# One copy ahead of the router's picks, and half a small matrix product behind two transposes: a reordering in a decoder layer

## The chip, the cores and the metric

The kernel runs on one core of a Trainium2 chip. A core has five engines with instruction queues of their own: TensorE (PE, with its weight loads as PEld), VectorE (DVE), ScalarE (ACT), GpSimd (POOL) and SyncE (SP, which issues most DMAs). Each takes its queue strictly in order, and they wait for each other by semaphores. The metric is the device time of the whole program in microseconds (us); lower is better.

## The reference

The input is 16 sequences (batches) of 256 rows of width 256. One decoder layer is computed: a retention block, a cross attention to 256 context rows of width 512, and a feed-forward block with 8 experts, of which each row uses two.

```python
x = x + retention(layernorm(x))            # 8 heads, decay mask instead of softmax, gated, normed per head
x = x + cross_attention(ctx, layernorm(x)) # 8 heads of 32, softmax over 256 masked context rows
x = x + experts(layernorm(x))

def experts(t):                            # t: the normed rows
    logits = silu(t @ rw1 + rb1) @ rw2 + rb2      # the router: 256 -> 256 -> 8
    vals, idx = top_k(logits, 2)
    w = softmax(logits masked to the two chosen)
    eh = silu(einsum('td,edh->teh', t, ew1) + eb1)
    eo = einsum('teh,ehd->ted', eh, ew2) + eb2
    return t + einsum('te,ted->td', w, eo)
```

## The kernel before

The program has two phases. The first computes retention, cross attention and the router for all batches; the second runs the experts over 72 tiles of 128 sorted rows. The change is in the first phase only.

The first phase is a software pipeline by hand. In `turn(i, r, x, z)` each engine's queue interleaves three batches: retention (`r_...`) of batch i, cross attention (`x_...`) of batch j = i - 1, and the router (`z_...`) of batch k = i - 2. There is a `turn` for each engine, and the order of its lines is the order of that engine's queue. Turn 1 has no router part, turns 2 to 14 are a hardware loop, turn 15 is written out with all three parts, turn 16 has no retention part (and the conversions of the experts' weights, `low_weights` and `high_weights`, fall into it), and the last router part follows alone.

Matrix products leave their results in eight PSUM banks. The r items go round three banks, the x items round four, the z items share one. A product waits until the item that had its bank before has been read: `r_free`, `x_free`, `z_free`. For retention item n that is item n - 3. Of the items that matter here: `R_V[1]` is item 7, and is read by ACT (`r_v`, written to `vc`); the scores of the eight heads are items 8 to 15, and DVE reads them (`r_decay`, written to `R`). So the scores of head 2 (item 10) wait for ACT's copy of item 7, and those of heads 3 to 5 wait for DVE's `r_decay` of heads 0 to 2.

What the change touches:

- `z_r1(k, g)` on PE is one half (output columns of group g) of the router's first layer for batch k: `t3T` times `w_r1`, into the z bank. The profile splits each fp32 matmul call in two, so a half is four MATMUL records `psum<-t3T,w_r`, both halves eight.
- `r_scores(i, R_TRIOS[n])` on PE are the retention scores of heads (0, 1, 2), (3, 4, 5) and (6, 7), records `psum<-qT,kT`. Around them PE transposes the softmax weights of batch j, `x_probs(j, t, r)` (records `psum<-ident,pr`), four groups for each half t of the rows.
- On DVE, `x_probs(j, 1, 1)` and `x_probs(j, 1, 3)` copy transposed weights from PSUM to `pT` (L1092; ACT copies groups 0 and 2). PE's `x_u` (records `psum<-pT,v`), the product of weights and values, needs all four groups of both halves.
- `z_pick` on DVE is the router's one-hot rows, weights and ids (12 small instructions, L1168 to L1181); PE's `z_rank` waits for `pick`. `x_rinv` is the reciprocal of the softmax sums in two parts (3 small instructions, L1097 to L1102); PE's transposes of `ri_parts` wait for it, and ACT copies them as `riT`.
- `r_z(i, 1)` on DVE (L1028) multiplies the retention output of the upper heads into `gate`; `r_rb` on PE reuses its bank, much later in the turn. `z_slots` (L1187 to L1198) computes the rows' slots, and `r_norm1b` the normed rows of the next batch.

Of the kernel before, what the change touches and what calls it, by code (L numbers as in the profile page):

```python
# [65 lines left out]
def build(nc, x, ctxT, maskrow, maskcol, wqkT, wvT, wgT, wpT, decay, wsT, bsk, bsv, wtT, bt, woT, bo,  # L66
# [11 lines left out]
    with ctx:  # L78
# [283 lines left out]
        def r_read(b, n):  # L362

            return r_by[R_ITEMS[n]], (b + 1) * r_all[R_ITEMS[n]] + R_ITEMS[:n + 1].count(R_ITEMS[n])
# [170 lines left out]
        def _(pe):  # L535
# [63 lines left out]
            def r_scores(b, trio):  # L599

                if 0 in trio:
                    pe.wait_ge(*r_read(b, R_KT))
                for h in trio:
                    pe.wait_ge(*r_free(b, R_S[h]))
                for block, (s0, t0, c0, c1) in enumerate(((0, 0, 0, T), (P, P, T, SC))):
                    for n, (a, w) in enumerate(PAIRS):
                        for h in trio:
                            g, r = h // HPG, DH * (h % HPG)
                            last = mm(rbank(R_S[h])[:, c0:c1], kT[r:r + DH, a, g, s0:s0 + P], qT[r:r + DH, w, g, t0:T],
                                      n == 0, n == 2)  # L610
                            if block == 1 and n == 2:
                                filled("r", last)
# [90 lines left out]
            def x_probs(b, t, r):  # L703

                n = X_P[t] + r
                pe.wait_ge(*x_read(b, X_S[t][r]))
                pe.wait_ge(*x_free(b, n))
                for s in range(TPB):
                    for g in range(KD):
                        last = nc.tensor.transpose(xbank(n)[:, (s * KD + g) * P:(s * KD + g + 1) * P],  # L710
                                                   pr[:, g * HPG + r, s * P:(s + 1) * P], ident[:])
                filled("x", last)
# [45 lines left out]
            def z_r1(b, g):  # L758
                if g == 0:
                    pe.wait_ge(*z_read(b, Z_T3))  # L760
                    pe.wait_ge(*z_free(b, Z_R1))
                for k in range(KD):
                    last = mm(zbank[:, g * T:(g + 1) * T], w_r1[:, k, g * P:(g + 1) * P], t3T[:, k, :],
                              k == 0, k == KD - 1)
                if g == KD - 1:
                    filled("z", last)
# [21 lines left out]
            def turn(i, r, x, z):  # L788

                j, k = i - 1, i - 2  # L790
                if r: r_xt(i)
                if x: x_y(j)
                if z: z_t3(k)
                if r: r_qk(i)
                if r: r_g(i, 0, 0)
                if r: r_g(i, 0, 1)
                if x: x_t2(j)
                if r: r_v(i, 0, 0)
                if r: r_v(i, 0, 1)
                if x: x_q(j)  # L800
                if x: x_v(j, 1)
                if r: r_qkt(i)
                if x: x_scores(j, 0)
                if r: r_v(i, 1, 0)
                if r: r_v(i, 1, 1)
                if z: z_r1(k, 0)
                if z: z_r1(k, 1)
                if r: r_scores(i, R_TRIOS[0])
                if x: x_probs(j, 0, 0)
                if x: x_probs(j, 0, 1)  # L810
                if r: r_scores(i, R_TRIOS[1])
                if x: x_probs(j, 0, 2)
                if x: x_probs(j, 0, 3)
                if r: r_scores(i, R_TRIOS[2])
                if x: x_scores(j, 1)
                if r: x_k(i)
                if r: r_out(i, 0)
                if z: z_lg(k)
                if r: r_g(i, 1, 0)
                if r: r_g(i, 1, 1)  # L820
                if x: x_probs(j, 1, 0)
                if x: x_probs(j, 1, 1)
                if r: r_out(i, 1)
                if x: x_probs(j, 1, 2)
                if x: x_probs(j, 1, 3)
                if z: z_rank(k)
                if r: r_var(i)
                if x: x_u(j)
                if x: x_rb(j)
                if r: x_v(i, 0)  # L830
                elif x: pe.drain().then_inc(x_filled, 1)
                if x: x_out(j, 0)
                if r: r_rb(i)
                if x: x_out(j, 1)
# [123 lines left out]
        def _(dve):  # L958
# [54 lines left out]
            def r_gate(b, n):  # L1013
                dve.wait_ge(th_g, 2 * b + n + 1)
                V.scalar_tensor_tensor(gate[:, 2 * n:2 * n + 2, :].rearrange("p a s -> p (a s)"),
                                       gate[:, 2 * n:2 * n + 2, :].rearrange("p a s -> p (a s)"), 1.0,
                                       rbank(R_G[n]), ALU.add, ALU.mult).then_inc(r_by_dve, 1)
# [71 lines left out]
            def x_probs(b, t, r):  # L1089
                n = X_P[t] + r  # L1090
                dve.wait_ge(x_filled, x_item(b, n))
                V.tensor_copy(pT[:, :, r::HPG, t * P:(t + 1) * P],  # L1092
                              xbank(n).rearrange("p (s g t) -> p s g t", s=TPB, g=KD)).then_inc(x_by_dve, 1)
# [48 lines left out]
            def z_r1(b):  # L1142

                dve.wait_ge(*z_read(b, Z_R1))
                V.scalar_tensor_tensor(r1[:].rearrange("p g t -> p (g t)"), r1th[:].rearrange("p g t -> p (g t)"), 1.0,
                                       r1[:].rearrange("p g t -> p (g t)"), ALU.add, ALU.mult).then_inc(r1_s, 1)
# [17 lines left out]
            def z_pick(b):  # L1164
                dve.wait_ge(topf_s, b + 1)
                for t in range(TPB):
                    for k in range(TOPK):
                        V.tensor_scalar(oh[:, t, k, :], iota8[:], topf[:, t, k:k + 1], None, ALU.is_equal  # L1168
                                        ).then_inc(oh_s, 1)
                dve.wait_ge(oh_s, TPB * TOPK * (b + 1))  # L1170
                V.tensor_tensor(pick[:], oh[:, :, 0, :], oh[:, :, 1, :], ALU.add).then_inc(pick_s, 1)
                dve.wait_ge(e2_s, b + 1)
                V.tensor_scalar(den[:], e2[:], 1.0, None, ALU.add).then_inc(den_s, 1)
                dve.wait_ge(den_s, b + 1)
                V.reciprocal(wt[:, :, 0], den[:]).then_inc(wt_s, 1)
                dve.wait_ge(wt_s, 2 * b + 1)
                V.tensor_tensor(wt[:, :, 1], wt[:, :, 0], e2[:], ALU.mult).then_inc(wt_s, 1)
                dve.wait_ge(wt_s, 2 * (b + 1))
                V.tensor_copy(xn3[:, :, C_ID], ids[:, tiles(b)])
                V.tensor_copy(xn3[:, :, C_W:C_W + TOPK], wt[:])  # L1180
                V.tensor_copy(xn3[:, :, C_E], topf[:, :, 0])  # L1181
# [26 lines left out]
            def turn(i, r, x, z):  # L1208
                j, k = i - 1, i - 2
                more = not isinstance(i, int) or i < B - 1  # L1210
                last = x and not r
                if r: r_low(i)
                if x: x_x1(j)
                if r: r_rotate(i, (0,))
                if x: x_norm2(j)
                if r: r_rotate(i, (1,))
                if x: low_t2(j)
                if z: z_sum(k)
                if r: r_gate(i, 0)
                if x: x_q(j)  # L1220
                if x: low_q(j)
                if last: low_weights(0, 1)
                if r: r_low_qk(i)
                if x: x_max(j, 0, range(4))
                if x: x_values(j)
                if r: r_decay(i, R_TRIOS[0])
                if x: x_probs(j, 0, 1)
                if r: r_decay(i, R_TRIOS[1])
                if x: x_probs(j, 0, 3)
                if r: r_decay(i, R_TRIOS[2])  # L1230
                if x: x_max(j, 1, range(4))
                if z: z_r1(k)
                if r: x_k(i)
                if more: r_norm1a(i + 1)
                if z: z_route(k)
                if r: r_z(i, 0)
                if r: r_gate(i, 1)
                if z: z_pick(k)
                if x: x_rinv(j)
                if x: x_probs(j, 1, 1)  # L1240
                if r: r_z(i, 1)
                if x: x_probs(j, 1, 3)
                if z: z_slots(k)
                if last: low_weights(1, 3)
                if more: r_norm1b(i + 1)
                if x: x_u(j)
                if last: low_weights(3, 7)
                if r: r_y(i)
                if x: x_x2(j)
                if x: x_norm3(j)  # L1250
# [653 lines left out]
```

## Time and profile before

| | |
|---|---|
| time, median of 3 runs | 1158.11 us (1155.27 to 1161.88) |
| time of the profiled execution | 1160.17 us |
| span of the profiled execution (first to last instruction) | 1158.1 us |
| PE busy | 1017.9 us, 88% of the span |
| DVE busy | 798.6 us, 69% |
| ACT busy | 575.9 us, 50% |
| POOL busy | 360.1 us, 31% |
| mean granted TensorE clock | 0.955 of full speed |

The profiled execution is 2.06 us above the median of the runs, and its span is 2.07 us shorter than its own time. Busy shares are means over both phases. Turn 1 begins near 60 us, turn 15 ends near 776 us, turn 16 near 826 us, and the experts run from about 859 us to the end. In a row of the trace, the first column is the start in us from the span's start, the second the length of the group in us, then engine, line, operation, the tiles written and read, and the count; in brackets is the idle time of that engine just ahead of it and what ended it.

### The profile page before, as it was taken

The page shows a single profiled execution, that of the slowest core. Times are in us where ns is not written, and L with a number is a line of the kernel's source. Part 1 is how long each engine was busy: PE and PEld are TensorE (multiplying, and loading weights), DVE is VectorE, ACT ScalarE, POOL GpSimd, SP SyncE. Part 2 cuts the span into 40 slices and gives each one's busy share as a digit, 9 for nine tenths or more (in the row PEclk, how much of TensorE's full clock was granted, in tenths as well). Part 3 has the DMA queues.
Part 4 walks back from the last instruction along what each step waited for, and adds up shares of the span by engine and source line. Part 5 has one row for each costly group of instructions (what it writes and reads, how often), then busy time and mean ns, then how long its engine had stood idle before and what let it go on. Part 6 is the DMA issues. An engine that isn't in the chain of part 4 may idle for free.

```text
span 1158.1 us, 28579 instructions
## 1 busy us (share of the span) xinstructions
PE 1017.9 (88%) x8480; PEld 868.6 (75%) x8481; DVE 798.6 (69%) x2148; ACT 575.9 (50%) x1416; POOL 360.1 (31%) x322
## 2 busy tenths in 40 slices
PE   4589999999999999999999999996439999999993
PEld 3478877778777777777787777875329999999993
DVE  5667878878788787787877878775855444444441
ACT  3244646446465464654645546556414444444441
POOL 1021232332432324323143241330413434434342
PEclk9789999999999999999999999997659999999997
DMA  6110110101101011010110101117124444444442
GB/s 196 65 33 1 42 51 24 44 18 41 58 19 41 18 41 59 18 41 18 41 59 18 41 18 41 51 64 266 29 75 65 69 68 70 67 72 68 70 65 28
DMA packets 46253, 62.94 MB, mean 54 GB/s; under 512 B 7936, under 2 KB 38672, under 8 KB 46096
## 3 DMA queue, kind: packets, MB, share of 16 engines
q1 hardware_dynamic: 31632, 44.01, 12.2%
q0 software_dynamic: 14016, 18.01, 9.6%
q10 hardware_dynamic: 576, 0.53, 0.2%
q8 instruction: 17, 0.28, 0.1%
q14 instruction: 12, 0.10, 0.0%
HBM read 39.01 MB, written 23.48 MB: 54 GB/s over the span
## 4 chain that ended last, share of the span: by engine, by line
PE 61%; DVE 23%; issue 8%; ACT 3%; DMA 3%; POOL 2%; DVEq 1%; SPq 0%; POOLq 0%; ACTq 0%
PE psum L537 55%; DVE R L1022 3%; PE psum L900 3%; DVE xn L974 3%; DVE stats L965 2%; DVE pT L1092 2%; PE psum L881 1%; DMA out<-yo,yi 1%; PE psum L554 1%; DVE xn L1066 1%; POOL rstd L1718 1%; DVE xc L1129 1%; DVE xb L1046 1%; DVE rot_a L998 1%; DVE oh L1168 1%
## 5 line engine op out<-in xcount | busy, mean ns | idle before, releaser
L1798 POOL DMA_INDIRECT out<-yo,yi x72 | 111.5, 1549 | 188.8 <-DMA out<-yo,yi 149.7
L1521 ACT ACTIVATE pr<-psum,nmx 128x256 f32<-128x256 f32 x256 | 118.0, 486 | 48.3 <-DVE nmx L1080 48.3
L537 PE MATMUL psum<-w,xT 128*128 x432 | 120.4, 415 | 0.4 <-DVE xT L1391 0.4
L537 PE MATMUL psum<-w,hT 128*128 x864 | 120.0, 288 | 0.3 <-issue 0.2
L1751 POOL DMA_INDIRECT slot_in<-xn,posu x64 | 67.0, 1047 | 170.2 <-DVE posu L1198 155.6
L537 PEld LDWEIGHTS psum<-w,hT 128*128 128x128 f32 x864 | 106.8, 189 | 0.7 <-issue 0.7
L1396 DVE TENSOR_TENSOR hT<-psum,hT 128x512 fp32r<-128x512 f32 x72 | 49.8, 692 | 77.2 <-ACT hT L1674 77.2
L1674 ACT ACTIVATE hT<-psum 128x512 fp32r<-128x512 f32 x72 | 43.1, 599 | 93.3 <-PE psum L900 93.3
L537 PEld LDWEIGHTS psum<-w,xT 128*128 128x128 f32 x432 | 77.3, 192 | 14.3 <-issue 0.8
L1728 POOL TENSOR_TENSOR ctx_l<-ctx_raw,ctx_h 128x1024 fp32r<-128x1024 f32 x16 | 38.1, 2382 | 160.2 <-ACT ctx_h L1507 160.2
L1080 DVE TENSOR_REDUCE nmx<-psum 128x2 f32<-128x512 f32 x128 | 79.6, 686 | 8.7 <-PE psum L537 7.5
L1022 DVE TENSOR_TENSOR R<-psum,DM 128x384 f32<-128x384 f32 x128 | 64.0, 552 | 22.5 <-PE psum L537 22.5
L1391 DVE TENSOR_TENSOR xT<-psum,xT 128x256 fp32r<-128x256 f32 x72 | 30.6, 425 | 67.5 <-ACT xT L1664 67.4
L1716 POOL TENSOR_SCALAR veps<-mv 128x2 f32<-128x2 f32 x48 | 10.5, 219 | 211.6 <-DVE mv L969 203.2
L710 PE MATMUL psum<-ident,pr 128*128 128x128 f32 x512 | 70.9, 282 | 1.4 <-ACT pr L1521 1.4
L537 PE MATMUL psum<-qT,kT 32*128 32x256 f32 (+1 forms) x768 | 44.8, 286 | 24.0 <-DVE R L1022 17.4
L537 PEld LDWEIGHTS psum<-qT,kT 32*128 32x128 f32 x768 | 38.2, 189 | 36.7 <-DVE R L1022 26.1
L710 PEld LDWEIGHTS psum<-ident,pr 128*128 128x128 f32 x512 | 57.2, 143 | 7.1 <-issue 2.6
L537 PE MATMUL psum<-w_p,gate 128*128 128x256 f32 x256 | 60.1, 389 | 0.2 <-DVE gate L1039 0.2
L554 PE MATMUL psum<-ident,xn 128*128 128x128 f32 x192 | 32.4, 294 | 31.5 <-DVE xn L974 31.5
L1664 ACT ACTIVATE xT<-psum 128x256 fp32r<-128x256 f32 x72 | 27.7, 385 | 64.6 <-PE psum L881 64.6
L537 PE MATMUL psum<-w_vc,xnT 128*128 128x512 f32 x192 | 53.9, 417 | 4.7 <-DVE w_vc L1268 4.7
(212 smaller groups left out, 2632.6 us busy)
## 6 DMA issues: line engine op xcount, KB each, us to landing
xt<-slot_in SPq DMA_DIRECT2D x72, 130.0 KB, 2.1
ctx_raw<-in_ctxT SPq DMA_DIRECT2D x16, 512.0 KB, 3.4
w<-in_ew SPq DMA_DIRECT2D x16, 512.0 KB, 6.4
xa<-in_x SPq DMA_DIRECT2D x16, 256.0 KB, 3.7
out<-xc SPq DMA_DIRECT2D x16, 256.0 KB, 2.1
mrow<-in_maskrow SPq DMA_DIRECT2D x16, 128.0 KB, 3.6
out<-yo,yi POOLq DMA_INDIRECT x72
pr<-in_wsT SPq DMA_DIRECT2D x1, 1024.0 KB, 9.9
```

What stands on the lines that cost most here:

```text
L537: return nc.tensor.matmul(o, l, r, start=first, stop=last)
L554: last = nc.tensor.transpose(bank[:, c * T + t * P:c * T + (t + 1) * P], src[:, t, c * P:(c + 1) * P], ident[:])
L710: last = nc.tensor.transpose(xbank(n)[:, (s * KD + g) * P:(s * KD + g + 1) * P], pr[:, g * HPG + r, s * P:(s + 1) * P], ident[:])
L900: last = nc.tensor.transpose(psum[:, 4 + slot, k * P:(k + 1) * P], hid[:, slot, k * P:(k + 1) * P], ident[:])
L1022: V.tensor_tensor(R[:, h, :], rbank(R_S[h])[:, 0:SC], DM[:, h, :], ALU.mult).then_inc(r_by_dve, 1)
L1080: V.tensor_reduce(nmx[:, t, r::HPG], xbank(n).rearrange("p (g s) -> p g s", g=KD), AX.X, ALU.max, negate=True).then_inc(nmx_s, 1)
L1396: V.tensor_tensor(hT[:, slot, 1, :], psum[:, 4 + slot, :], hT[:, slot, 0, :].bitcast(f32), ALU.subtract).then_inc(hT_lo, 1)
L1521: ins = A.activation(pr[:, h, :], xbank(n)[:, g * T:(g + 1) * T], ACT.Exp, bias=nmx[:, t, h:h + 1], accum_out=rsum[:, t, h:h + 1])
L1674: A.activation(hT[:, slot, 0, :], psum[:, 4 + slot, :], ACT.Copy).then_inc(hT_hi, 1)
L1728: G.tensor_tensor(ctx_l[:].rearrange("p c s -> p (c s)"), ctx_raw[:].rearrange("p c s -> p (c s)"), ctx_h[:].rearrange("p c s -> p (c s)") ...
L1751: G.indirect_dma_start(slot_in[:, :], bass.IndirectOffsetOnAxis(ap=posu[:, t, k:k + 1], axis=0), xn3[:, t, :], None).then_inc(scattered, 16)
L1798: G.indirect_dma_start(out[:, :], bass.IndirectOffsetOnAxis(ap=yi[:, k:k + 1], axis=0), yo[:, k, :], None, compute_op=ALU.add).then_inc(ad ...
```

## The change

Two edits of order. Nothing is added or left out.

```diff
 # PE's turn
                 if r: r_v(i, 1, 0)
                 if r: r_v(i, 1, 1)
                 if z: z_r1(k, 0)
-                if z: z_r1(k, 1)
                 if r: r_scores(i, R_TRIOS[0])
                 if x: x_probs(j, 0, 0)
                 if x: x_probs(j, 0, 1)
+                if z: z_r1(k, 1)
                 if r: r_scores(i, R_TRIOS[1])
                 if x: x_probs(j, 0, 2)
                 if x: x_probs(j, 0, 3)
 # DVE's turn
                 if z: z_route(k)
                 if r: r_z(i, 0)
                 if r: r_gate(i, 1)
+                if x: x_probs(j, 1, 1)
                 if z: z_pick(k)
                 if x: x_rinv(j)
-                if x: x_probs(j, 1, 1)
+                if x: x_probs(j, 1, 3)
                 if r: r_z(i, 1)
-                if x: x_probs(j, 1, 3)
                 if z: z_slots(k)
```

PE's queue in turn 15, around the first two groups of retention scores (`qT,kT`); `x4` and `x2` count matmul calls of the router's first layer, and `ident,pr` x8 are two groups of transposed weights:

```order
 L537 MATMUL psum<-w_vc,xnT 128x512 x6
-L537 MATMUL psum<-t3T,w_r 128x256 x4
+L537 MATMUL psum<-t3T,w_r 128x256 x2
 L537 MATMUL psum<-qT,kT 128x256 x9
 L537 MATMUL psum<-qT,kT 128x128 x9
 L710 MATMUL psum<-ident,pr 128x128 x8
+L537 MATMUL psum<-t3T,w_r 128x256 x2
 L537 MATMUL psum<-qT,kT 128x256 x9
 L537 MATMUL psum<-qT,kT 128x128 x9
```

Half of the router's first layer now stands behind the first scores and the two transposed groups, directly ahead of the second scores. The loop and, without scores, turn 16 are changed alike.

DVE's queue in turn 15, from the gate of the upper heads (L1015) to the slots (L1187):

```order
 L1028 TENSOR_TENSOR gate<-psum,gate 128x512
 L1015 SCALAR_TENSOR_TENSOR gate<-gate,psum 128x512
+L1092 COPY pT<-psum 128x4x128
 L1168 TENSOR_SCALAR oh<-iota,topf 128x8 x4
 L1171 TENSOR_TENSOR pick<-oh 128x16
...
 L1092 COPY pT<-psum 128x4x128
 L1028 TENSOR_TENSOR gate<-psum,gate 128x512
-L1092 COPY pT<-psum 128x4x128
 L1187 TENSOR_TENSOR row<-psum,run 128x16
 L1190 TENSOR_TENSOR run<-psum,run 128x8
```

One of the two copies to `pT` now stands ahead of the picks, and the other ahead of the second L1028 instead of behind it. The work between L1015 and L1187 is the same.

## Rows read from the trace of the kernel before

**Rows 1.** Windows: one turn; busy us of each engine, then granted clock, DMA share, GB/s

```profile
490.40:538.20 47.80, 44.65 (x416) 37.45 (x415) 38.62 (x99) 26.14 (x69) 15.11 (x16) 1.00 0.10 36
```

**Rows 2.** PE's waits, 120 to 790 us: us in total, times, longest

```profile
PE psum L537 <- DVE pT L1092: 18.1, 28, 1.1
PE psum L537 <- DVE R L1022: 7.7, 14, 0.6
```

**Rows 3.** Timeline of PE, end of turn 10

```profile
524.58 1.03 PE L710 MATMUL psum<-ident,pr 128*128 128x128 f32 x8
527.05 1.09 PE L710 MATMUL psum<-ident,pr 128*128 128x128 f32 x8
528.75 0.39 PE L718 MATMUL psum<-ident,ri_parts 128*16 128x128 f32 x2
530.27 1.97 PE L537 MATMUL psum<-pT,v 128*32 128x256 f32 x32 [1.14 <-DVE pT L1092]
```

**Rows 4.** Timeline of DVE, the same stretch

```profile
526.02 0.62 DVE L1168 TENSOR_SCALAR oh<-iota,topf 128x8 f32<-128x8 f32 x4
...
527.67 0.25 DVE L1097 RECIPROCAL rinv<-rsum 128x16 f32<-128x16 f32 x1
...
528.16 0.17 DVE L1102 TENSOR_TENSOR ri_parts<-rinv,ri_parts 128x16 fp32r<-128x16 f32 x1
528.26 0.69 DVE L1092 COPY pT<-psum 128x512 f32<-128x512 f32 x1
528.87 0.68 DVE L1028 TENSOR_TENSOR gate<-psum,gate 128x512 f32<-128x512 f32 x1
529.46 0.68 DVE L1092 COPY pT<-psum 128x512 f32<-128x512 f32 x1
```

**Rows 5.** Timeline of ACT, the same stretch

```profile
530.86 0.47 ACT L1487 ACTIVATE vc<-psum,eps 128x256 f32<-128x256 f32 x1
532.32 0.60 ACT L1449 ACTIVATE xn<-psum 128x512 f32<-128x512 f32 x1 [0.99 <-PE psum L537]
```

**Rows 6.** Timeline of PE, the router's first layer and the first scores

```profile
509.05 1.89 PE L537 MATMUL psum<-t3T,w_r 128*128 128x256 f32 x8
510.87 0.91 PE L537 MATMUL psum<-qT,kT 32*128 32x256 f32 x18
511.71 1.09 PE L710 MATMUL psum<-ident,pr 128*128 128x128 f32 x8
513.35 0.91 PE L537 MATMUL psum<-qT,kT 32*128 32x256 f32 x18 [0.55 <-DVE R L1022]
```

**Rows 7.** Timeline, the weight loads of the first scores

```profile
510.87 0.77 PEld L537 LDWEIGHTS psum<-qT,kT 32*128 32x128 f32 x18 [0.33 <-ACT vc L1449]
```

**Rows 8.** Timeline of ACT and DVE, the same stretch

```profile
510.18 0.61 ACT L1449 ACTIVATE vc<-psum 128x512 f32<-128x512 f32 x1
511.81 1.49 DVE L1022 TENSOR_TENSOR R<-psum,DM 128x384 f32<-128x384 f32 x3 [0.89 <-PE psum L537]
```

**Rows 9.** Timeline of turn 1, which has no router part

```profile
81.29 0.61 ACT L1449 ACTIVATE vc<-psum 128x512 f32<-128x512 f32 x1
...
82.05 0.91 PE L537 MATMUL psum<-qT,kT 32*128 32x256 f32 x18 [1.85 <-ACT vc L1449]
```

**Rows 10.** Timeline of turn 16, which has no retention part

```profile
798.36 0.63 PE L710 MATMUL psum<-ident,pr 128*128 128x128 f32 x4 [0.29 <-ACT pr L1521]
...
799.28 0.63 PE L710 MATMUL psum<-ident,pr 128*128 128x128 f32 x4 [0.28 <-ACT pr L1521]
...
806.87 3.65 PE L710 MATMUL psum<-ident,pr 128*128 128x128 f32 x16
...
808.39 0.63 DVE L1168 TENSOR_SCALAR oh<-iota,topf 128x8 f32<-128x8 f32 x4
...
810.53 1.28 DVE L1092 COPY pT<-psum 128x512 f32<-128x512 f32 x2
...
811.91 3.64 PE L537 MATMUL psum<-pT,v 128*32 128x256 f32 x32 [0.65 <-DVE pT L1092]
```

## The prediction

> **What bounds the kernel now.** I began with the windows, one turn at a time. The turns of the loop are alike to a hundredth: 47.80 us, of which PE is busy for 44.65 us at full clock, DVE for 38.62 us [rows 1]. So the first phase is bound by PE, and a turn can get shorter only by the 3.15 us in which PE stands still. The view of PE's waits says where. In the 14 turns that hold all three parts it waits for DVE's copies to `pT` and for DVE's `R` [rows 2]. The timeline of one turn places them: 1.14 us ahead of `x_u` [rows 3] and 0.55 us ahead of the second scores [rows 6]. 14 times 0.55 is 7.7, the total of the view. Each edit aims at one of these waits. The question is whether what PE does next can really start sooner.
>
> **Part A, DVE's order.** Before, the picks start at 526.02, `x_rinv` at 527.67 and the first copy to `pT` at 528.26, `r_z` at 528.87, the second copy at 529.46, done at 530.14 [rows 4]. PE starts `x_u` at 530.27, 0.13 us later [rows 3]. From start to start the picks cost 1.65 us, `x_rinv` 0.59, a copy 0.61, `r_z` 0.59.
>
> After, from the same 526.02: copy (its transposes are through at 524.58 + 1.03 = 525.61, so it finds its input ready [rows 3]), picks from 526.63, `x_rinv` from 528.28, second copy from 528.87 (input there at 527.05 + 1.09 = 528.14), done at 529.55. That is 0.59 us sooner, the price of the one `r_z` that no longer stands ahead. PE's `x_u` can start at 529.68.
>
> Does something else hold `x_u`? `pick` comes 0.61 us later: done by about 527.5, while PE reaches its product after 527.05 + 8 transposes, near 528.0; hidden by half a microsecond. `ri_parts` comes at 528.16 + 0.17 + 0.61 = 528.94, and PE stands at its transposes from 528.75 [rows 3, 4]: they start at about 529.05 and end at 529.44, still before 529.68. Behind them ACT has `riT`, a table load and the logarithm; the logarithm started at 530.86 and moves to 531.15 at most, ending at 531.6. ACT's next, the copy of `x_u`'s result, began at 532.32 because PE ended then [rows 5]; it moves to 531.73. So the cover is thin there (about 0.1 us), but holds. `r_z` itself ends at 530.15 instead of 529.55, and PE wants its bank only some 5 us later; `z_slots` and all that follow it on DVE keep their time, because the sum of work ahead of them is the same. Part A: -0.59 us in each of 14 turns, -8.3 us.
>
> **Part B, half of the router's first layer.** Both halves take 510.87 - 509.05 = 1.82 us from start to start, a half 0.87 to 0.91 [rows 6]. If only PE counted, the scores of heads 0 to 2 would start 0.9 us earlier, DVE would be through with `R` 0.9 us earlier (it waited 0.89 us for them [rows 8]), and the wait of 0.55 us ahead of the second scores would be gone.
>
> But the first scores can't start earlier. They need the bank that ACT empties with `vc`, from 510.18 to 510.79 [rows 8]; the weight loads of these scores start at 510.87 after a wait of 0.33 us for exactly that [rows 7]. Without any router work ahead, in turn 1, PE waited 1.85 us for ACT's `vc` and started 0.76 us after ACT had started it [rows 9]; in the loop that is 0.69 us [rows 6, 8]. ACT's copy hangs on the exponentials ahead of it in ACT's queue, and these on DVE's maxima, which nothing here moves. So the first scores stay at 510.87 (at worst 510.94), and in place of the moved half PE idles 0.9 us.
>
> The Trainium skill ("Perfetto Trace Analysis", section "DVE / Act Engine Instruction") says that such an instruction's end in the profile is where it pushes its semaphore, and that others see it only after that. The trace agrees: 0.08 us from the end of `vc` to the scores. By this rule part B gains nothing at the first scores; by PE's own row, which shows no wait there, it would gain 0.55 us a turn.
>
> From there: scores 0.84 us, two groups of transposes (8 in 1.03 us, about 0.97 from start to start), half of the router layer 0.87 to 0.91, so the second scores start at 510.87 + 2.68 to 2.72 = 513.55 to 513.59 instead of 513.35. DVE's `R` is done at 511.81 + 1.49 = 513.30 as before and no longer the last to come. The wait of 0.55 goes, work of 0.9 comes in, and the rest is +0.22 us (0.15 to 0.31 with the two latencies of `vc`). Behind it `R` of heads 3 to 5, the copies, the second maxima all follow the scores without slack. Part B: +0.22 us in 14 turns, +3.1 us.
>
> **The ends.** Turn 1 has only part A, and there little to gain: estimate -0.1 us. Turn 16 loses on both. Its half of the router layer (0.9 us) falls between groups of transposes that wait only 0.29 and 0.28 us for ACT; what comes out behind them is 0.35 to 0.6 us late. Its copy that now leads waits for transposes at half speed: 16 of them took 3.65 us from 806.87, so the first eight are through at about 808.65, while the picks had started at 808.39. The copies then end about 0.28 us later than 811.81 [rows 10]. The chain of work that ended last runs through both places. Together +0.8 us (0 to 0.9).
>
> **The sum.** -8.3 + 3.1 - 0.1 + 0.8 = -4.5 us. On the profiled execution that is 1160.2 to 1155.7, on the median of the runs 1158.1 to **1153.6 us**, 0.39% faster. A measurement of this kernel tells about 0.5% (5.8 us) from no change, so this counts as the same.
>
> **The rivals.**
>
> - *The first scores do move* (chance 0.08). If PE's own end of the router layer is what starts them, part B gives -0.55 us: 14 x (-1.14) + 0.7 = -15.3 us, 1143 us. For it: the scores start with no idle time of PE. Against it: the weight loads' wait and turn 1.
> - *Part B costs nothing* (0.17). If the moved half lies in the old wait almost whole, or later slack takes the 0.22 us back, there remains 14 x (-0.59) + 0.7 = -7.6 us, 1150.5 us. For it: the 0.55 us hide most of it. Against: the second scores lead to DVE's `R` and back to PE without a gap.
> - *Slower: ACT's logarithm becomes the last to come* (0.07). In part A the riT chain has 0.1 us of cover. If the transposes of `ri_parts` are later than worked out, each 0.1 us beyond that cover comes off the gain; from 0.47 us on (0.1 of cover and the turn's net of 0.37) a turn gains nothing, and with the full 0.59 us lost the sum is 3.1 + 0.8 = +3.9 us, 1162 us. Against it: DVE runs these small instructions back to back.
> - *Slower: the clock* (0.03). PE gets a new idle gap of 0.9 us in each turn. If its clock fell to the lower level (1.2 GHz) for the stretch behind, work would double: 8 transposes take 1.03 us at the upper level [rows 3] and 16 took 3.65 at the lower [rows 10], 0.8 us more for each eight, some 2 us a turn, +28 us, 1186 us. Against it: a turn already holds a gap of 1.14 us and is granted 1.00 throughout [rows 1, 3]. The Trainium skill ("TensorE: Matmul & The Clock Gate", "The HAM clock gate") says that an idle PE falls back to half speed and busy work releases it; by that rule more idle time is a risk, and here the total idle time goes down.
>
> My forecast itself has 0.65. With it goes +-2 us for the parts' bounds and the scatter of the runs (1155.3 to 1161.9), so its own range is 1150.5 to 1157. The range over the cases takes in the free part B and the lost part A, and leaves out the first rival and the clock: 1148.5 to 1160. Faster by over 0.5% means below 1152.3: all of the first rival, most of the second, and a small part of the forecast's scatter, 0.30. Slower by over 0.5% needs above 1163.9: the clock, and little of the third, 0.05. The same: 0.65.
>
> **What would show it.** A: PE's wait ahead of `x_u` is 0.5 to 0.6 us instead of 1.14, and ACT's copy of its result still waits for PE. B: PE waits about 0.9 us for ACT's `vc` ahead of the first scores, and not at all for `R` ahead of the second, which start 2.7 us after the first (2.48 before). A turn takes 47.4 us. I'd be wrong if the first scores moved relative to `vc`, if the 0.22 us did not reach the end of the turn, or if DVE's shifted copy met a wait that the order before had hidden.

## The result, and the profile after

| | before | changed |
|---|---|---|
| time, median of 20 runs each | 1157.28 us (1153.82 to 1161.88) | 1154.09 us (1150.07 to 1157.38) |
| profiled execution, span | 1158.1 us | 1153.2 us |
| its own time | 1160.17 us | 1155.26 us |
| mean granted TensorE clock | 0.955 | 0.952 |

The ratio to the kernel before is 0.9975, 95% interval 0.9963 to 0.9987: faster by 2.9 us (1.5 to 4.3), where 4.5 us were forecast. By the prediction's bound of 0.5% that counts as the same. The ratios here and below compare fast runs alone: one execution of the kernel before, of 2060.34 us, was in a slow state and is left out.

One turn of the loop in the profile after, as windows (columns as in [rows 1]):

```profile
441.83:489.27 47.44, 44.74 (x416) 37.34 (x415) 38.63 (x99) 26.16 (x69) 15.22 (x16) 1.00 0.11 36
```

It is 0.36 us shorter than the turn of [rows 1], with the same work on each engine and full clock. Over turns 2 to 14 the mean (from the start of one product of `w_p` and `gate` to the next) went from 47.84 to 47.48 us: 13 turns gave 4.7 us.

PE's waits after, 120 to 785 us (us in total, times, longest), which answer to [rows 2]:

```profile
PE psum L537 <- ACT vc L1449: 10.9, 14, 1.0
...
PE psum L537 <- DVE pT L1092: 5.3, 27, 0.2
PE psum L718 <- DVE ri_parts L1102: 3.2, 13, 0.3
...
PE psum L537 <- DVE R L1022: 0.2, 1, 0.2
```

The wait for `R` is gone and one for ACT's `vc` stands in its place, larger. The wait for `pT` is down from 18.1 to 5.3 us, with 3.2 us of a new one for `ri_parts` beside it. The timeline of PE from the router's first layer to the second scores answers to [rows 6]:

```profile
507.93 1.02 PE L537 MATMUL psum<-t3T,w_r 128*128 128x256 f32 x4
509.72 0.91 PE L537 MATMUL psum<-qT,kT 32*128 32x256 f32 x18 [0.76 <-ACT vc L1449]
510.56 1.09 PE L710 MATMUL psum<-ident,pr 128*128 128x128 f32 x8
511.49 1.03 PE L537 MATMUL psum<-t3T,w_r 128*128 128x256 f32 x4
512.45 0.90 PE L537 MATMUL psum<-qT,kT 32*128 32x256 f32 x18
```

ACT and DVE in the same stretch, which answer to [rows 8]:

```profile
509.06 0.61 ACT L1449 ACTIVATE vc<-psum 128x512 f32<-128x512 f32 x1
510.66 1.49 DVE L1022 TENSOR_TENSOR R<-psum,DM 128x384 f32<-128x384 f32 x3 [0.86 <-PE psum L537]
```

The first scores start 0.66 us after `vc` has started, 0.69 before: they moved by 0.03 us, where half a product would have given 0.87. DVE still waits 0.86 us for them. From the first scores to the second it is 2.73 us, 2.48 before: +0.25 us. DVE's `R` is done at 512.15, before PE asks for it at 512.45.

The end of the turn on PE, which answers to [rows 3]:

```profile
528.17 0.38 PE L718 MATMUL psum<-ident,ri_parts 128*16 128x128 f32 x2 [0.25 <-DVE ri_parts L1102]
528.78 1.97 PE L537 MATMUL psum<-pT,v 128*32 128x256 f32 x32 [0.23 <-DVE pT L1092]
```

On DVE, which answers to [rows 4]:

```profile
525.12 0.68 DVE L1092 COPY pT<-psum 128x512 f32<-128x512 f32 x1
525.72 0.62 DVE L1168 TENSOR_SCALAR oh<-iota,topf 128x8 f32<-128x8 f32 x4
...
527.86 0.18 DVE L1102 TENSOR_TENSOR ri_parts<-rinv,ri_parts 128x16 fp32r<-128x16 f32 x1
527.96 0.69 DVE L1092 COPY pT<-psum 128x512 f32<-128x512 f32 x1
528.57 0.68 DVE L1028 TENSOR_TENSOR gate<-psum,gate 128x512 f32<-128x512 f32 x1
```

The second copy starts 2.84 us after the first (527.96 - 525.12) and is done at 528.65; from there to the product of `pT` and `v` it is 0.13 us, as before. PE's idle time ahead of that product is 0.48 us in two pieces, 1.14 before. On ACT, the logarithm and the copy of the product's result, which answer to [rows 5]:

```profile
530.27 0.47 ACT L1487 ACTIVATE vc<-psum,eps 128x256 f32<-128x256 f32 x1
530.83 0.60 ACT L1449 ACTIVATE xn<-psum 128x512 f32<-128x512 f32 x1
```

The copy starts 2.05 us after the product (530.83 - 528.78), as before (532.32 - 530.27), so it still waits for PE. The wait is now too short for the view to print: the logarithm ends at 530.74, 0.09 us ahead of the copy.

**Where the span went.** The two profiled spans differ by 4.9 us, but not all of that is the change. From marks on PE: ahead of turn 1 -3.9 us (60.33 to 56.43), turn 1 +5.65 (47.15 to 52.80), turns 2 to 14 -4.7, turn 15 -0.4, turn 16 up to the product of `pT` and `v` +0.96 (35.55 to 36.51), the rest -2.5. The edits touch nothing ahead of turn 1, and a second profile of the kernel before (below) has its first mark at 56.30 us and 341.8 us for the rest, where the first has 60.33 and 346.2: both are scatter. In turn 1 it is the clock; these windows of 80 to 90 us are of the kernel before and of the changed one (the last three columns: granted clock, DMA share, GB/s):

```profile
80.00:90.00 10.00, 7.24 (x106) 6.28 (x106) 8.25 (x17) 6.20 (x22) 2.39 (x1) 1.00 0.10 30
```

```profile
80.00:90.00 10.00, 10.00 (x89) 8.78 (x87) 6.65 (x13) 3.63 (x12) 2.37 (x1) 0.50 0.01 2
```

One execution had the lower level (1.2 GHz) there, the other not. Two single profiles therefore can't be subtracted whole; turns 2 to 15 can, as they are at full clock in both.

### The profile page after: what moved, and what is told of

Read it like the earlier page. It is cut to its first block, busy times and chain, and to the rows that moved or that the text cites. A ratio compares the mean times of both kernels' runs of the same rounds, so it can differ in the third digit from the quotient of the medians.

```text
span 1153.2 us, 28579 instructions
## 1 busy us (share of the span) xinstructions
PE 1021.0 (89%) x8480; PEld 869.6 (75%) x8481; DVE 798.7 (69%) x2148; ACT 576.0 (50%) x1416; POOL 361.7 (31%) x322
## 4 chain that ended last, share of the span: by engine, by line
PE 59%; DVE 21%; issue 7%; ACT 5%; DMA 3%; POOL 2%; DVEq 1%; SPq 0%; PEldq 0%; POOLq 0%; PEld 0%; ACTq 0%
PE psum L537 52%; DVE pT L1092 3%; PE psum L900 3%; DVE xn L974 2%; PE psum L710 2%; DVE stats L965 2%; ACT pr L1521 2%; DMA out<-yo,yi 2%; PE psum L881 1%; PE psum L554 1%; DVE nmx L1080 1%; DVE R L1022 1%; DVE xn L1066 1%; POOL rstd L1718 1%; DVE xc L1129 1%
## 5 line engine op out<-in xcount | busy, mean ns | idle before, releaser
L1521 ACT ACTIVATION_READ_ACCUMULATOR pr<-psum,nmx 128x1 f32 x256 | 56.0, 219 | 0.0
```

The source lines that it names most:

```text
L1521: ins = A.activation(pr[:, h, :], xbank(n)[:, g * T:(g + 1) * T], ACT.Exp, bias=nmx[:, t, h:h + 1], accum_out=rsum[:, t, h:h + 1])
```

## Experiments

Each kernel was timed several times beside the kernel before, on the same chip, except where one execution is said. "Turn" is the mean of turns 2 to 14 in its profile.

**DVE's order alone.**

```diff
                 if r: r_gate(i, 1)
+                if x: x_probs(j, 1, 1)
                 if z: z_pick(k)
                 if x: x_rinv(j)
-                if x: x_probs(j, 1, 1)
-                if r: r_z(i, 1)
                 if x: x_probs(j, 1, 3)
+                if r: r_z(i, 1)
```

> Only DVE's order is changed; PE's queue is that of before. Theory: the two edits act apart, DVE's gives 0.6 us a turn. PE's wait ahead of x_u falls from 1.14 to about 0.5 us, the wait of 0.55 us ahead of the second scores stays, a turn takes 47.2 us; over 14 turns -8.5 us, with the last turn +0.3: -8 us, ratio 0.993. Rival (the whole is smaller than its parts, something else takes back what the copy gives): turn 47.4 or more, ratio 0.9975 as with both edits.

Measured: ratio 0.9919 (0.9897 to 0.9941), turn 47.23 us. Ahead of the second scores the wait for `R` is still 0.54 us; ahead of the product of `pT` and `v` stand the same 0.25 and 0.23 us as with both edits. Part A is worth -0.61 us a turn. The rival falls, and DVE's order alone is faster than both edits together (0.9975).

**PE's order alone.**

```diff
                 if z: z_r1(k, 0)
-                if z: z_r1(k, 1)
                 if r: r_scores(i, R_TRIOS[0])
                 if x: x_probs(j, 0, 0)
                 if x: x_probs(j, 0, 1)
+                if z: z_r1(k, 1)
```

> Only PE's order is changed; DVE's queue is that of before. Theory: the first scores are held by ACT's vc, so the moved half costs its 0.9 us less the wait of 0.55 us it fills: turn 48.05 us (+0.25), over 14 turns +3.5 us, with the last turn +0.5: +4 us, ratio 1.0035. Rival (the moved half is free, the whole of the result is DVE's): turn 47.8 us, ratio 1.000. Rival (PE's edit gains and DVE's is what disappoints): turn 47.3 us, ratio 0.993.

Measured: ratio 1.0016 (0.9997 to 1.0036), turn 48.08 us, +0.24 against before. The time by itself can't tell this from no change; the profile can, since each turn shows it. PE's timeline of a turn:

```profile
465.45 1.02 PE L537 MATMUL psum<-t3T,w_r 128*128 128x256 f32 x4
467.25 0.91 PE L537 MATMUL psum<-qT,kT 32*128 32x256 f32 x18 [0.77 <-ACT vc L1449]
468.08 1.09 PE L710 MATMUL psum<-ident,pr 128*128 128x128 f32 x8
469.01 1.03 PE L537 MATMUL psum<-t3T,w_r 128*128 128x256 f32 x4
469.97 0.91 PE L537 MATMUL psum<-qT,kT 32*128 32x256 f32 x18
```

It is the picture of the changed kernel: 2.72 us from scores to scores. The two edits add up: -0.61 + 0.24 = -0.37 us, and both together gave -0.36. Neither the free part B nor a gaining one is left.

**The cause of the new wait taken away.** Both edits, and ACT's copy one place earlier:

```diff
 # ACT's turn
                 if x: x_exp(j, 0, 0)
-                if x: x_exp(j, 0, 1)
                 if r: r_v(i, 1)
+                if x: x_exp(j, 0, 1)
```

> Both edits, and on ACT the copy vc of the second half of the values one place earlier, ahead of the second group of exponentials instead of behind it (0.9 us earlier). Theory: with the cause of the wait gone the first scores follow the first half of the router layer directly, 0.87 us earlier, DVE's R too, and the moved half then pays: turn 46.6 us, over 14 turns -12 us against the changed kernel, turn 1 another -0.9 us, 1141 us, ratio 0.986 to before. Rival (the idle time ahead of the first scores is PE's own or another wait behind vc): the turn stays at 47.4 us, ratio 0.997.

Measured: ratio 0.9808 (0.9784 to 0.9831), turn 46.63 us, 0.84 less than with both edits alone. PE's timeline:

```profile
497.55 1.02 PE L537 MATMUL psum<-t3T,w_r 128*128 128x256 f32 x4
498.50 0.91 PE L537 MATMUL psum<-qT,kT 32*128 32x256 f32 x18
499.34 1.09 PE L710 MATMUL psum<-ident,pr 128*128 128x128 f32 x8
500.27 1.03 PE L537 MATMUL psum<-t3T,w_r 128*128 128x256 f32 x4
501.23 0.91 PE L537 MATMUL psum<-qT,kT 32*128 32x256 f32 x18
```

Five groups, no wait. The same move of half a product that costs 0.24 us a turn now belongs to a gain. The time gained against before (22 us) is more than the 17 us that turns 2 to 15 explain (13 x 1.21 and 1.3 in turn 15); turn 1 may have the rest, below.

**The early copy without PE's edit.** DVE's edit and the early `vc`, PE as before.

> DVE's edit and the early vc on ACT, but PE's queue as before (both halves of the router layer ahead of the first scores). Theory: here PE's own work ends at nearly the time at which vc was ready, so the early vc brings only 0.09 us a turn: turn 47.1 us, with turn 1 -0.9 us: about -2 us to DVE's edit alone, 1147 us, ratio 0.991. The wait of 0.55 us for R ahead of the second scores stays. Rival (the early vc is worth its 0.9 us by itself, whatever the order of PE): turn 46.3 us, ratio 0.982.

Measured: ratio 0.9891 (0.9871 to 0.9911), turn 47.24 us, the same as DVE's edit alone (47.23). So with the whole router layer ahead of the first scores an earlier `vc` is worth nothing in these turns, not even the 0.09 us that I expected; the wait for `R` is 0.55 us. From the start of the router's first layer to the first scores it is 1.82 us here and in the kernel before, though `vc` now ends 0.99 us ahead of them and not 0.08. In the kernel before it was therefore PE's own work that ended last, and `vc` stood only 0.03 us behind it, as the first scores' small move shows. In turns 2 to 15 neither ACT's edit nor PE's pays without the other. The program as a whole took 3.3 us less than with DVE's edit alone (medians 1148.26 and 1151.59 us; the intervals of the two ratios overlap); in the profiles that difference lies in turn 1, which took 47.09 and 50.62 us. The profile of this run also corrects a reading. Weight loads of PE:

```profile
456.61 0.76 PEld L537 LDWEIGHTS psum<-qT,kT 32*128 32x128 f32 x18 [0.33 <-issue]
```

The gap of 0.33 us ahead of these weight loads is here as well, with `vc` done long before. In [rows 7] it was put down to `vc`, and was no wait for it.

**Which of two conditions ends last before the weighted sum.** Both edits, and on DVE

```diff
                 if x: x_probs(j, 1, 1)
+                if x: x_rinv(j)
                 if z: z_pick(k)
-                if x: x_rinv(j)
                 if x: x_probs(j, 1, 3)
```

> Both edits, and on DVE x_rinv ahead of the picks instead of behind them (the sum of DVE's work ahead of the second copy is the same). In the changed kernel PE waits 0.25 us ahead of the transposes of ri_parts and 0.23 us ahead of the product of pT and v. Theory: the second copy to pT sets the product's start, and the wait for ri_parts only splits the same idle time in two. Here the first wait goes, the second grows to 0.5 us, and the turn stays at 47.43 us. Rival (ri_parts, and behind it ACT's riT, table load and logarithm, is what ends last): the turn falls to 47.2 us. Against both: pick comes 0.6 us later, and if PE's rank product waits for it by more than 0.25 us the turn gets longer.

Measured (one execution): turn 47.46 us, as with both edits (47.48). PE's timeline:

```profile
480.38 0.39 PE L718 MATMUL psum<-ident,ri_parts 128*16 128x128 f32 x2
481.18 1.97 PE L537 MATMUL psum<-pT,v 128*32 128x256 f32 x32 [0.41 <-DVE pT L1092]
```

The wait for `ri_parts` is gone, the turn isn't shorter: the second copy to `pT` is what ends last. ACT's copy of the product's result waits 0.26 us for PE in this kernel and 0.09 us in the changed one, where 0.1 us of cover was forecast.

**Turn 16 in the old order.** Both edits in turns 1 to 15 only (the lines are guarded by `r`).

> Both edits in turns 1 to 15, and turn 16 in the order of before on PE and DVE. Theory: in turn 16 both edits only cost. From the start of that turn's gate times w_p product to the start of its pT times v product the kernel before took 35.55 us and the changed one 36.51; here 35.6, so 0.9 us back. Rival (turn 16's extra time comes from the clock or the weights' DMAs and not from the order): it stays at 36.5.

Measured (one execution): 34.97 us for the stretch from the turn's start to the product of `pT` and `v`; turns 2 to 14 take 47.47 us. Over all profiles the stretch takes 34.97 to 35.55 us in the four with the order of before and 36.48 to 37.32 in three of the four with both edits; the fourth, with the early `vc`, has 35.39. The totals don't settle the cost, because the granted clock in turn 16 goes up and down between the two levels in every profile and differs from one to the next. The two places that the edits touch do. DVE's copies, in the changed kernel (before: [rows 10]):

```profile
805.95 0.69 DVE L1092 COPY pT<-psum 128x512 f32<-128x512 f32 x1 [0.51 <-PE psum L710]
...
809.48 3.12 PE L537 MATMUL psum<-pT,v 128*32 128x256 f32 x32 [0.26 <-issue]
```

The copy that now leads waits 0.51 us for its transposes, and from there to the product it is 3.53 us, as from the picks before (811.91 - 808.39 = 3.52). From the router's logits on DVE (L1150) to the product it is 5.33 us in all six profiles with DVE's new order in turn 16, and 4.85 to 4.86 in all five with the old: +0.47 us. PE's side, before and then changed:

```profile
796.54 0.63 PE L710 MATMUL psum<-ident,pr 128*128 128x128 f32 x4 [0.59 <-ACT pr L1521]
...
800.78 0.63 PE L537 MATMUL psum<-k2T,q2T 32*128 32x256 f32 x12 [0.88 <-DVE pT L1092]
```

```profile
793.61 0.63 PE L710 MATMUL psum<-ident,pr 128*128 128x128 f32 x4 [1.45 <-ACT pr L1521]
...
794.99 1.03 PE L537 MATMUL psum<-t3T,w_r 128*128 128x256 f32 x4
795.86 1.12 PE L710 MATMUL psum<-ident,pr 128*128 128x128 f32 x8
797.85 0.62 PE L537 MATMUL psum<-k2T,q2T 32*128 32x256 f32 x12 [0.88 <-DVE pT L1092]
```

It is 4.24 us from the first of these transposes to the next product in both: at full clock the moved half is free here, since the waits for ACT take it in. The same 4.24 us stand in all six profiles with PE's old order and in three of the five with the new. In the other two (PE's order alone, and the early `vc` in turn 1 alone) the clock was at its lower level in this stretch, and it took 5.83 us. With PE's order alone:

```profile
802.29 0.63 PE L710 MATMUL psum<-ident,pr 128*128 128x128 f32 x4 [1.45 <-ACT pr L1521]
...
803.71 1.92 PE L537 MATMUL psum<-t3T,w_r 128*128 128x256 f32 x4
...
808.12 0.63 PE L537 MATMUL psum<-k2T,q2T 32*128 32x256 f32 x12 [0.87 <-DVE pT L1092]
```

What is left of the 0.96 us between the first two profiles lies ahead of both places.

**Turn 1's wait.** Both edits, and the early `vc` only where there is no router part:

```diff
                 if x: x_exp(j, 0, 0)
+                if r and not z: r_v(i, 1)
                 if x: x_exp(j, 0, 1)
-                if r: r_v(i, 1)
+                if r and z: r_v(i, 1)
```

> Both edits, and the early vc on ACT in turn 1 alone, where PE waits 1.85 us for vc ahead of the first scores. The 14 turns with all three parts are those of the changed kernel (47.43 us). Theory: the wait of 1.85 us in turn 1 lets the granted clock fall to half for some 10 us in most executions; with the wait at 0.93 us the clock stays up, so turn 1 takes 46 to 47 us where it took 52.8 in the changed kernel's profile: -0.9 us always and another -3 to -5 us in those executions, 1150 us, ratio 0.993 to 0.995. Rival (the fall of the clock there is independent of this wait): the clock is seen at half in turn 1 here too, and the time is only 0.9 us under the changed kernel's, ratio 0.9965.

Measured: ratio 0.9933 (0.9909 to 0.9957), turn 1 45.59 us; after its first 3 us, which are at the lower level, the granted clock is 1.00 to its end. Turns 2 to 14 take 47.45 us, as expected. The median, 1150.2 us on a chip where before took 1157.7, fits the expected 0.993 to 0.995.

**The kernel before, profiled again.**

> The kernel before, unchanged, for a second profile. Theory on turn 1's clock: with the wait of 1.85 us ahead of the first scores the granted clock falls to half in about three of four executions, whatever the edits, so here it is probably at half between 82 and 94 us and turn 1 takes about 51 us (47.15 in the first profile). Rival (the edits cause it): it stays at 1.00 and turn 1 takes 47.2 us. Turns 2 to 14 take 47.80 us either way.

Measured (one execution): turns 47.85 us, turn 1 50.35 us, and the window of 80 to 90 us

```profile
80.00:90.00 10.00, 10.00 (x86) 9.23 (x87) 6.07 (x11) 3.98 (x16) 2.37 (x1) 0.51 0.01 2
```

is at half clock, with not one line changed. The edits don't cause it.

**The fastest version.** Both edits in turns 1 to 15, turn 16 in the old order, the early `vc` everywhere.

> Both edits in turns 1 to 15, the early vc in every turn, and turn 16 in the order of before. Theory: the turns of the early vc (46.57 us) and the 0.9 us of turn 16: 1 us under the kernel with the early vc, 1138 us against a kernel before of 1160, ratio 0.980. Rival (turn 16's part is hidden by the wait for the first rows of the experts): no different from the early vc alone, 0.981.

Measured: ratio 0.982 (0.9793 to 0.9847), turn 46.65 us. It is not to be told from the early `vc` alone (0.9808, 0.9784 to 0.9831). Both are 20 to 22 us faster than the kernel before and, by the ratios, 18 to 19 faster than the changed one. Turn 16 took 35.40 us here and 35.39 with the early `vc` alone: the 0.47 us of DVE's old order are there, but in the other profile PE's product of `w_r` and `r` had more of the higher clock (1.23 us against 1.74) and gave back as much.

## Why the prediction was right, point by point

**Part A held.** Forecast -0.59 us a turn, measured alone -0.61. The second copy is done one `r_z` sooner, and PE takes the product 0.13 us after it, both as worked out. The transposes of `ri_parts` wait (0.25 us), as forecast, without setting the end; the run with `x_rinv` first shows that. The cover on ACT was 0.09 us where 0.1 was forecast.

**Part B held in sign and size, with one of its rows misread.** Forecast +0.22 us, measured 0.24 alone and 0.25 from scores to scores with both. (The rows give 0.20 to 0.31; the lower bound of 0.15 follows from none of them.) The bank that ACT's `vc` frees does hold the first scores once half a product is gone from in front of them: turn 1 [rows 9] had shown that they need it, and taking the wait's cause away turned the cost into a gain. But in the kernel before it did not set their start. The gap ahead of the weight loads [rows 7] was no wait for it, and the 0.08 us from its end to the scores were not its latency, which is 0.05 us in the changed kernel. PE's own end and ACT's copy fell within 0.03 us of each other, and that the forecast of "no move" came so near rests on this; with `vc` 0.9 us sooner they moved by 0.84 us. The new wait is 0.76 us in turns 2 to 14 (0.98 in turn 15), where 0.9 was forecast.

**The ends.** Turn 16 was forecast at +0.8 us, and the first two profiles differ by 0.96, but that agreement is luck. The forecast had 0.35 to 0.6 us for the moved half on PE and 0.28 for DVE's copy. Measured were 0 on PE at full clock, 1.6 in the two of five profiles in which the clock was low there, and 0.47 on DVE. Turn 1's -0.1 us is hard to see beside a clock that moves that turn by 3 to 6 us; the one pair of profiles in which it did not fall behind the first scores has 47.15 us in the old order and 47.04 with both edits.

**The sum** of the measured parts is -4.7 (turns 2 to 14), -0.4 (turn 15) and +0.5 (turn 16): -4.6 us, or -3.0 where turn 16 loses its 1.6 us to the clock. The forecast was -4.5, and the runs gave -2.9 (1.5 to 4.3), so the forecast's change lies just outside their interval while its time lies inside its range. Whether the difference is scatter or a larger share of executions with a low clock in turn 1 or 16, no run tells. It stays open.

**A reading of the loop** was too clean: the turns of the kernel before are not alike to a hundredth but take 47.79 to 48.21 us, 47.84 in the mean. Nothing in the sum hangs on it.

**The rivals.** *The first scores move* and *part B costs nothing* fell to the run with PE's order alone. *ACT's logarithm becomes the last to come* did not happen, by 0.09 us. *The clock* fell in none of turns 2 to 15, although each has a new gap of 0.76 us or more. Where it does fall I had not looked: in turn 1, with or without the change, and in turn 16, where the moved half leaves a longer wait.

## What to carry to other kernels

Before work is moved away from in front of an instruction, ask what that instruction waits for beside its own engine's queue: here another engine's copy was ready just as the moved work ended, so the start could hardly move, and work that had been free cover became 0.24 us of cost. When two releases coincide, neither the chain nor one engine's idle time tells them apart; an order in which one of them is out of the way does, and here it was the early copy. And two edits may pay only together: half the product behind the transposes cost 0.24 us a turn, the early copy gave nothing in the loop, both gave 0.6 us against DVE's edit alone. At the ends of a loop, compare the places that an edit touches and not the totals: turn 16's total came near its forecast with both of its terms wrong.

## What the runs showed of the hardware

The granted clock of TensorE fell to its lower level (1.2 GHz) for some 10 to 14 us after the first scores of turn 1 in five of the seven profiles in which PE had waited 1.83 to 1.85 us ahead of them, and turn 1 then took 50.3 to 52.8 us instead of 47.0 to 47.2. In the four profiles in which the early `vc` had cut that wait to 0.93 us it did not fall there, and turn 1 took 45.4 to 47.1 us. (The first 3 to 6 us of turn 1 are at the lower level in every profile.) That a shorter wait prevents the fall is likely by this count, not shown: seven and four executions are few. This and the shorter wait itself are where the early copy's gain beyond its turns can come from. The Trainium skill ("TensorE: Matmul & The Clock Gate", "The HAM clock gate") says that the clock follows how busy PE has been; these rows agree in so far as the fall comes behind a turn's longest idle time, though not in every execution. In turns 2 to 15, where no wait of PE in any profile is longer than 1.15 us, the granted clock fell in none. In turn 16 PE waits 1.45 us for ACT ahead of the first transposes of softmax weights where half of the router's first layer has been moved away from in front of them, and 0.4 to 0.6 us where it has not. The clock was low in the stretch behind in two of the five profiles with the long wait and in none of the six with the short one; again few, so likely and not shown.
